# Attention and experts on one core: one ring of hidden tiles, a fourth slot of exponentials, value products in pairs

**Trace summary.** The page is one execution under the profiler, slowest core; times in us unless marked ns, Lnnn a source line. Parts: engine busy times, 40 slices in busy tenths (PEclk is TensorE's granted clock), DMA queues, the critical chain, the costliest instruction groups (busy, mean ns, idle before and its releaser), DMA issues. The chain is left out here.

```text
span 762.5 us, 12242 instructions
## 1 busy us (share of the span) xinstructions
PE 681.3 (89%) x3944; PEld 307.2 (40%) x3944; DVE 550.9 (72%) x1235; ACT 447.7 (59%) x873; POOL 254.9 (33%) x440
## 2 busy tenths in 40 slices
PE   3498998999999999999999999999999999996255
PEld 1242333325434545444345354445344354344124
DVE  7468787887688888886778888877778888312244
ACT  1223675765676757746677858465677766872211
POOL 3435211304123267235223355144232261333301
PEclk9998999999999999999999999999999999998578
DMA  8454232060031334134031414531310500301030
GB/s 201 117 95 83 37 65 48 15 161 6 3 56 26 101 120 98 34 130 71 12 65 47 145 34 82 163 68 22 40 39 22 174 2 6 133 11 35 14 126 14
DMA packets 59535, 51.83 MB, mean 68 GB/s; under 512 B 12080, under 2 KB 55888, under 8 KB 58448
## 3 DMA queue, kind: packets, MB, share of 16 engines
q1 hardware_dynamic: 59472, 51.06, 27.7%
HBM read 39.61 MB, written 8.01 MB: 62 GB/s over the span
## 5 line engine op out<-in xcount | busy, mean ns | idle before, releaser
L981 DVE TENSOR_REDUCE nmx<-psM 128x1 f32<-128x512 f32 (+3 forms) x608 | 377.0, 658 | 87.0 <-PE psM L765 70.0
L670 ACT ACTIVATE pT<-psS 128x512 f32<-128x512 f32 x576 | 317.5, 596 | 158.8 <-PE psS L788 153.3
L765 PE MATMUL psM<-KT,QT 72*128 72x512 bf16 (+3 forms) x768 | 214.2, 337 | 3.6 <-DVE nmx L981 1.9
L788 PE MATMUL psS<-QT,KT 128*128 128x512 bf16 x576 | 195.3, 386 | 3.6 <-ACT pT L670 2.3
L799 PE MATMUL psO<-pT,vx 128*32 128x512 f32 x1152 | 153.7, 606 | 0.0
L597 POOL TENSOR_TENSOR hs<-hg,cb 128x512 f32<-128x512 f32 x63 | 79.4, 1271 | 141.9 <-DVEq L1079 82.7
L765 PEld LDWEIGHTS psM<-KT,QT 72*128 72x128 bf16 x768 | 72.6, 101 | 99.3 <-DVE nmx L981 68.2
L761 PE MATMUL psM<-tri,identb 128*128 128x128 bf16 (+2 forms) x352 | 90.2, 256 | 5.0 <-DVE nmx L981 3.2
L788 PEld LDWEIGHTS psS<-QT,KT 128*128 128x128 bf16 x576 | 56.0, 98 | 76.4 <-ACT pT L670 47.9
L849 PEld LDWEIGHTS psY<-w,hs 128*128 128x128 f32 x512 | 72.5, 196 | 22.3 <-issue 16.0
L849 PE MATMUL psY<-w,hs 128*128 128x128 f32 x512 | 74.6, 281 | 7.2 <-DVE hs L1096 6.3
(11 more groups left out here) (127 smaller groups left out, 558.1 us busy)
## 6 DMA issues: line engine op xcount, KB each, us to landing
cb<-c_scr SPq DMA_DIRECT2D x8, 2304.0 KB, 8.6
QT<-q_scr SPq DMA_DIRECT2D x144, 64.0 KB
q_scr<-qp SPq DMA_DIRECT2D x8, 384.0 KB, 2.5
KT<-KT SPq DMA_DIRECT2D x8, 288.0 KB
o_scr<-osb SPq DMA_DIRECT2D x128, 18.0 KB
xt<-x SPq DMA_DIRECT2D x8, 256.0 KB, 3.5
xr<-x SPq DMA_DIRECT2D x8, 256.0 KB, 3.1
oT<-o_scr SPq DMA_DIRECT2D x8, 256.0 KB, 3.3
```

Source lines behind the costliest of these rows:

```text
L670: nc.scalar.activation(pT[:, n % SLOTS, :, QC * r:QC * (r + 1)], psS[:, r % 2, :].rearrange("p (h t) -> p h t", h=H), ACT.Exp, scale=float ...
L765: m = mm(ps[:, j, :], QT[0:ROW_MAX, h, P * i:P * (i + 1)], KT[0:ROW_MAX, b % 2, 0, lo:hi], start=not diagonal, stop=True, skip_group_check ...
L788: mm(psS[:, r % 2, :].rearrange("p (h t) -> p h t", h=H), KT[:, b % 2, v, P * kt:P * (kt + 1)], QT[:, :, t0:t0 + QC], start=True, stop=Tru ...
L981: v.tensor_reduce(cut[:, heads[0]:heads[-1] + 1], psM[:, n % 2, 0:len(heads) * (hi - lo)].rearrange("p (h k) -> p h k", h=len(heads)), AX. ...
```

**Starting point.**

- time, median of 3 runs (lowest, highest): 767.23 us (762.06, 767.27)
- profiled execution, its time and its span: 764.29 us, 762.5 us
- TensorE matmul busy: 681.3 us, 89%
- VectorE busy: 550.9 us, 72%
- ScalarE busy: 447.7 us, 59%
- GpSimd busy: 254.9 us, 33%
- mean granted clock of TensorE: 0.964

**Reference program.**

```python
# x: (4, 1024, 128) f32; 16 heads of 8; one shared key and value head; 8 experts of 128, top 2
def attention(x):
    q = rope(x @ Wq + bq)            # 16 heads
    k = rope((x @ Wk + bk)[:, :, None, :])   # one head
    v = (x @ Wv + bv)[:, :, None, :]
    att = einsum('bthd,bThd->bhtT', q, k) / sqrt(8)
    att = softmax(where(causal, -inf, att))
    return einsum('bhtT,bThd->bthd', att, v).reshape(B, T, C) @ Wo + bo

def moe(x):
    probs = softmax(x @ router_w)
    combine = top-2 probabilities at their experts, 0 elsewhere
    h = silu(einsum('nd,edf->nef', x, w1))
    routed = einsum('ne,ned->nd', combine, einsum('nef,efd->ned', h, w2))
    gate, up = split(x @ shared_gate_up)
    return routed + sigmoid(x @ shared_gate_w) * ((silu(gate) * up) @ shared_down)

x = x + layernorm(attention(layernorm(x)))
x = x + layernorm(moe(layernorm(x)))
```

**Change tried.**

- `SLOTS`, the number of slots of `pT`, goes from 3 to 4.
- The tiles `th`, `hg`, `hs` (three slots each) and `shd` become one ring `hb` of five slots. The tanh writes a slot; the gate and the weight multiply in place; the tanh waits until the output product of five experts earlier is done.
- The orders of all engines are written anew. On TensorE the 144 `V` items stand in 72 adjacent pairs (before no two were adjacent). In the last unit seven `H` items stand ahead of the first `Y` (before five).
- The input of the units behind the attention gets a stream of its own ("N"), and the units are lists of (sequence, first tile, tiles). Both lists hold the same eight units of four tiles as before, so shapes are unchanged.

```diff
-SLOTS = 3
-NU = 2 * B
+SLOTS = 4
+RING = 5
+A_UNITS = [(b, HT * c, HT) for b in range(B) for c in range(2)]
+O_UNITS = [(b, HT * c, HT) for b in range(B) for c in range(2)]
...
+NU = len(O_UNITS)
...
     "PE": """
-        AAKAKAKAAKMMMMMMTMMMAMMKMMMMMSMSMSMSMMVMMTMAMMAMMKMMTMMMMSSMMSSMSSMVMMSSMAMMSSVMMSSKMSMSVMMTSMSAMMSS
-        VMMSSAMMVKMSMSMSMSMMSMSMSMSVTMMSSVMMSSMSMSVMMSSMSMSVMMSSMSMSVMMSSMSMSMSVMMSSMSMSMSVTMMSSVMMSSMMVMMOM
...
-        YYSVOMMSHMSMSVMMSSYMYMSMSHMMSSVMMSSYMSYSVTSHSSVHSSYYSHSSVSHSSVSHSSVSSSSYYSSVSSHSSVSSYYSSVSSVSSHSSVSS
-        YSYSVSSHYVYHYYYYHYYYYHYYOOOHHOHHHYYHYYHYYHYYHYYHYYYYYYYY""",
+        AAKAKAKAAKMMMMMMTMMMAMMKMMMMMSMSMSMSMMVMMTMAMMAMMKMMTMMMMMMSMSMSMSMSMSMSMSMSVVTMMSSSMSMVMMSSAMMSSK
+        MSMSMSMSVVMMSSAMMSSAMMSSKMSMSVVTMMSSMSMSMSMSMMVVMMAMSMSAMMSSAMSMSVMMSSSMSMSMSMSSMSMVVTMMSSMSMSMSMMOM
...
+        OMMSSOMSMSHMSSYYSSVVOMSMSHMSMSYMSYSHTSSVVSSYYSSHSSYHSSVVSSYHSSYYSHSSSVVSSHSSSHYYSSYYSSVVSSYYSSYYSSHS
+        SVVSSYYSSHSYYVVHYYHYYHYYOOOHHOHHHHHYYYYHYYYYHYYHYYYYYYYY""",
...
-        th = sb("th", [P, SLOTS, BANK])
-        hg = sb("hg", [P, SLOTS, BANK])
-        hs = sb("hs", [P, SLOTS, BANK])
-        shd = sb("shd", [P, BANK])
+        hb = sb("hb", [P, RING, BANK])
...
+        def hidden(u, e):
+            return hb[:, (G * u + e) % RING, 0:P * O_UNITS[u][2]]
+        def weights(e, n):
+            return cb[:, n * e:n * (e + 1), :].rearrange("p i t -> p (i t)")
...
 # GpSimd, weight (VectorE has the same in the last unit)
                 if u != LAST_U:
                     pool.wait_ge(s["cb_done"], after(16 * (u + 1)))
-                    pool.wait_ge(s["ye_ps"], after(k - SLOTS + 1))
                     pool.wait_ge(s["hg_done"], after(k + 1))
-                    pool.tensor_tensor(hs[:, e % SLOTS, :], hg[:, e % SLOTS, :], cb[:, e, :],
-                                       ALU.mult).then_inc(s["hs_done"], 1)
+                    pool.tensor_tensor(hidden(u, e), hidden(u, e), weights(e, n), ALU.mult).then_inc(s["hs_done"], 1)
...
 # ScalarE, tanh
-                    act.wait_ge(s["sg_done"], after(G * u + e - SLOTS + 1))
+                    act.wait_ge(s["ye_ps"], after(G * u + e - RING + 1))
                     act.wait_ge(s["h_written"], after((G + 1) * u + e + 1))
-                    copy(th[:, e % SLOTS, :], hidden_bank(u, e)[0], ACT.Tanh, scale=0.5).then_inc(s["th_done"], 1)
+                    copy(hidden(u, e), hidden_bank(u, e)[0][:, t], ACT.Tanh, scale=0.5).then_inc(s["th_done"], 1)
...
 # VectorE, gate
-                dve.wait_ge(s["hs_done"], after(G * u + e - SLOTS + 1))
                 dve.wait_ge(s["th_done"], after(G * u + e + 1))
-                v.scalar_tensor_tensor(out=dst, in0=th[:, e % SLOTS, :], scalar=1.0, in1=hidden_bank(u, e)[0],
+                v.scalar_tensor_tensor(out=hidden(u, e), in0=hidden(u, e), scalar=1.0, in1=hidden_bank(u, e)[0][:, t],
                                        op0=ALU.add, op1=ALU.mult).then_inc(s["h_read"], 1)
```

More of the change, by code:

```diff
@@ L35 @@
 VW = 32
-SLOTS = 3
-NU = 2 * B
+SLOTS = 4
+RING = 5
+A_UNITS = [(b, HT * c, HT) for b in range(B) for c in range(2)]
+O_UNITS = [(b, HT * c, HT) for b in range(B) for c in range(2)]
+A_BEFORE = [sum(n for _, _, n in A_UNITS[:u]) for u in range(len(A_UNITS) + 1)]
+O_BEFORE = [sum(n for _, _, n in O_UNITS[:u]) for u in range(len(O_UNITS) + 1)]
+A_OF = {(b, i): u for u, (b, i0, n) in enumerate(A_UNITS) for i in range(i0, i0 + n)}
+O_OF = {(b, i): u for u, (b, i0, n) in enumerate(O_UNITS) for i in range(i0, i0 + n)}
+NU = len(O_UNITS)
 LAST_U = NU - 1
@@ L78, in streams @@
             st["V"] += [("V", b, n)] + ([("evac", b, i)] if kt == i else [])
[L79 to L91, removed]
+    for u, (b, i0, n) in enumerate(A_UNITS):
+        st["A"] += [("a_stat", u, 0), ("a_aggr", u, 0)] + [("a_norm", u, i) for i in range(n)]
+        st["A"] += [(x, u, 0) for x in ("a_turn", "a_q", "a_qs", "a_sum", "a_hi", "a_rest", "a_mid", "a_lo", "a_send")]
+        st["K"] += [(x, u, 0) for x in ("a_kv", "a_rope", "a_split", "a_kT", "a_kv_send")]
+    for u, (b, i0, n) in enumerate(O_UNITS):
+        st["O"] += [(x, u, 0) for x in ("o_read", "o_div", "o_inv", "o_dT", "o_aT", "o_proj", "o_st2", "o_ag2")]
+        st["O"] += [("o_n2", u, i) for i in range(n)] + [("o_x1", u, 0), ("o_st3", u, 0), ("o_ag3", u, 0)]
+        st["O"] += [("o_n3", u, i) for i in range(n)]
+        st["O"] += [(x, u, 0) for x in ("o_turn", "o_rt", "o_ex", "o_top", "o_cT", "o_cb")]
+        st["H"] += [("o_h", u, e) for e in range(G + 1)]
+        for e in range(G):
+            st["Y"] += [("o_w", u, e), ("o_y", u, e)] + ([("o_y2", u, e)] if n > 2 else [])
+        st["Y"] += [("o_st4", u, 0), ("o_ag4", u, 0)] + [("o_n4", u, i) for i in range(n)] + [("o_out", u, 0), ("o_store", u, 0)]
     return st
@@ L109 @@
[L109 to L113, removed]
@@ L314, in _, with a_load @@
         def _(sp):
-            def a_load(b, c, used):
-                sp.wait_ge(s["xh_done"], after(HT * (2 * b + c - 1)))
+            def a_load(u, _, used):
+                b, i0, n = A_UNITS[u]
+                sp.wait_ge(s["xh_done"], after(A_BEFORE[max(u - 1, 0)]))
                 sp.sem_inc(s["passed"], 1)
-                sp.dma_start(xt[:, c, :, :], xb[b, c]).then_inc(s[f"x_loaded{c}"], 16)
+                sp.dma_start(xt[:, u % 2, 0:n, :], xb[b, :, i0:i0 + n]).then_inc(s[f"x_loaded{u % 2}"], 16)
             def c_mask(b, par, used):
@@ L337, in load_rest, with a_send @@
                     sp.dma_start(dst, src).then_inc(s["w_loaded"], 16)
-            def a_send(b, c, used):
-                u = 2 * b + c
-                for g in (2 * c, 2 * c + 1):
-                    sp.wait_ge(s[f"q_rows{g}"], after(NQR * b))
-                    sp.sem_inc(s["passed"], 1)
+            def a_send(u, _, used):
+                c = u % 2
+                b, i0, n = A_UNITS[u]
+                if u >= 2:
+                    b2, j0, n2 = A_UNITS[u - 2]
+                    for g in range(j0 // 2, (j0 + n2) // 2):
+                        sp.wait_ge(s[f"q_rows{g}"], after(NQR * (b2 + 1)))
+                        sp.sem_inc(s["passed"], 1)
                 sp.wait_ge(s["q_lo"], after(u + 1))
-                sp.dma_start(q_scr[c].rearrange("a p t -> p a t"), qp[:, c, :, :]).then_inc(s[f"q_sent{c}"], 16)
+                sp.dma_start(q_scr[c].rearrange("a p t -> p a t")[:, :, 0:P * n], qp[:, c, :, 0:P * n]).then_inc(s[f"q_sent{c}"], 16)
             def a_rows(b, g, used):
-                c = g // 2
+                u = A_OF[b, 2 * g]
+                c = u % 2
                 if b == 0:
-                    sp.wait_ge(s["const_v"], after(c + 1))
+                    sp.wait_ge(s["const_v"], after(g // 2 + 1))
                     sp.sem_inc(s["passed"], 1)
@@ L355, in a_rows @@
                     sp.sem_inc(s["passed"], 1)
-                sp.wait_ge(s[f"q_sent{c}"], after(16 * (b + 1)))
+                sp.wait_ge(s[f"q_sent{c}"], after(16 * (u // 2 + 1)))
                 t = slice(QUARTER * g, QUARTER * (g + 1))
-                th_ = slice(QUARTER * (g % 2), QUARTER * (g % 2 + 1))
+                t0 = QUARTER * g - P * A_UNITS[u][1]
                 for a in range(PARTS):
@@ L453, in _ @@
             for c in range(2):
-                sp.wait_ge(s[f"stored{c}"], after(16 * B))
+                sp.wait_ge(s[f"stored{c}"], after(16 * len(O_UNITS[c::2])))
         @block.gpsimd
@@ L505, in o_ag4 @@
[L505 to L511 removed]
+                pool.tensor_scalar(ve, m_v[:, 0:n, 1], EPS, None, ALU.add).then_inc(s[step_sem], 1)
+                pool.tensor_scalar(neg, m_v[:, 0:n, 0], -1.0, None, ALU.mult).then_inc(s[step_sem], 1)
+                pool.wait_ge(s[step_sem], after(3 * u + 2))
@@ new lines, in scale_of, with a_aggr, o_ag2 @@
+                pool.tensor_tensor(rs[:, 0, 0:n], ve, half_pow[:, 0:n], ALU.pow).then_inc(s[step_sem], 1)
+                pool.wait_ge(s[step_sem], after(3 * u + 3))
+                pool.tensor_tensor(rs[:, 1, 0:n], neg, rs[:, 0, 0:n], ALU.mult).then_inc(s[rs_sem], 1)
+            def a_aggr(u, _, used):
+                pool.wait_ge(s["xh_done"], after(A_BEFORE[u]))
+                scale_of(A_UNITS[u][2], A_BEFORE[u], u, mv, veps, rstd, "a_mv", "a_veps", "a_rstd")
+            def o_ag2(u, _, used):
+                pool.wait_ge(s["xh2_done"], after(O_BEFORE[u]))
+                n = O_UNITS[u][2]
+                scale_of(n, 2 * O_BEFORE[u], 2 * u, omv, oveps, orstd, "o_mv", "o_veps", "o_rstd")
@@ new lines, in o_ag3, with o_ag4, a_sum @@
+            def o_ag3(u, _, used):
+                pool.wait_ge(s["yn_done"], after(O_BEFORE[u + 1]))
+                n = O_UNITS[u][2]
+                scale_of(n, 2 * O_BEFORE[u] + n, 2 * u + 1, omv, oveps, orstd, "o_mv", "o_veps", "o_rstd")
+            def o_ag4(u, _, used):
+                pool.wait_ge(s["zn_done"], after(O_BEFORE[u]))
+                scale_of(O_UNITS[u][2], O_BEFORE[u], u, emv, eveps, erstd, "e_mv", "e_veps", "e_rstd")
+            def a_sum(u, _, used):
```

(203 more changed lines are left out.)

426 lines of the change are left out of this document (187 added, 239 removed).

**Estimate beforehand.** The prediction took TensorE as the limit from 100 to 600 us. From 767 us it took 12 for pairs of value products and 2 for the tail, giving 753 us, range 743 to 766.

**After the run.** Run time went up by 0.98%.

| | before | after |
|---|---|---|
| time, median of 10 runs (lowest, highest) | 766.57 us (762.06, 768.76) | 773.5 us (770.93, 776.97) |
| ratio after to before | | 1.0098, 95% interval 1.0075 to 1.0122 |
| profiled span | 762.5 us | 774.4 us |
| TensorE matmul busy | 681.3 us | 678.3 us |
| mean granted clock | 0.964 | 0.959 |

The change made the kernel 1.0% slower. The two traces are of single executions: of 764.29 us before, 2.3 us under the median, and of 776.24 us after, 2.7 us over it. So the terms read from them add up to more than the 6.9 us between the medians. Steps 0, 3, 10 and 21 of each sequence stay single.

The account below looks back on a forecast made before the run.

Parts of the forecast that it names:

- The step that failed: TensorE, busy 99.16 of 100 us, limits from 100 to 600 us, so time saved per item comes off the total.
- loads, widths and arithmetic stay: Whole kernel: the change leaves loads, widths and arithmetic as they were; no time was put on them.
- The saving of a pair: On TensorE, each adjacent pair of value products drops one entry and exit, 0.23 us; taken as 0.2 us, 12 us in all.
- The count of 72 pairs: On TensorE, 144 value products make 72 pairs, of which some 62 lie where TensorE is the limit.
- VectorE's slack absorbs the pairs: During pairs VectorE may idle 0.6 us each; its slack of 17 us in 100 should absorb that, 14 pairs costing 8.
- the contrary case: TensorE waits for maxima or exponentials after each pair, 37 us in 62 pairs; two thirds ends at 779 us; slower by over 1%: 0.10.
- The tail: In the last unit, two more hidden products of 0.85 us ahead of the first output product take off 1.7 us.

**Why the prediction was wrong.**

The prediction was 753 us, 743 to 766; the kernel took 773.5 us against 766.57 us, a ratio of 1.0098 (1.0075 to 1.0122).

**The main cause: two late broadcasts.** Ahead of each output projection stands a chain: the softmax denominators' inverses are stored to DRAM, broadcast back, and multiplied in. In the second and the fourth of the eight units, the new order of the DMA queue issues nine 64 KB transfers of query rows, not needed for 100 us, directly ahead of the 32 KB store of the inverses. The store then landed after 7.5 and 8.0 us, and the broadcast of the inverses was issued 7.6 and 8.1 us after it, where the kernel before has 2.7 and 1.6 us. TensorE stood 4.9 and 4.3 us before the output projection; in each stop its granted clock fell from full to half, 1.2 GHz, and stayed there for 6.8 us. With those transfers moved behind the broadcast, and nothing else changed, the store landed in 2.0 and 1.5 us, both stops and both slow stretches were gone and the kernel took 762.65 us, 10.9 us less, and 0.5% less than before the change (ratio 0.9948, 0.9925 to 0.997). The Trainium skill, in "DMA: Bandwidth & Descriptors", "Queues, rings and completion order", says that descriptors on each DMA engine are consumed in ring order. The trace agrees: the same store took 7.5 us right behind the nine transfers, and 2.0 us with them moved behind the broadcast.

**The step that failed** was the one from TensorE's items to the sum. The prediction held that TensorE is the limit from 100 to 600 us, that "loads, widths and arithmetic stay", and so that what an item saves comes off the time. It put the orders, apart from the pairs, at nothing, without a reason. All of the loss was in the orders: the new tiles, slots and waits with the old orders took 766.39 us, ratio 0.9988 (0.9966 to 1.0009). The loads did stay, but not their places in the queue, and a busy share of 99% before said nothing of whether the next order would feed TensorE as well.

**The saving of a pair was right, in sum too low.** It was put at 0.2 us, 12 us in all, from 0.09 us to enter and 0.14 us to leave a value product. A pair takes 1.85 us to the next item, two single products 1.98 and a second entry of 0.09: 0.22 us, or 14 us in 64 pairs. What TensorE's items lasted beyond the least time of their shape, on either side of a value product, fell from 36.9 to 18.8 us, 18.1 us; the 4 us beyond the 14 were not taken apart, and other waits fall there too, as one of 1.4 us at 120 us in the kernel before. With all 64 pairs split in the changed kernel it took 791.48 us, 18 us more than with them. The count of 72 pairs was wrong, there are 64 and 16 single products.

**That VectorE's slack absorbs the pairs was half right.** With the same 64 pairs put into the old orders on TensorE alone, the kernel took 792.8 us instead of 766.39: 16.7 us were saved at the value products and 35.6 us were lost waiting before the first and the second score products, for maxima and exponentials above all. So the slack of 17 us in 100 did not absorb them by itself; this is the contrary case that the prediction gave at 779 us, TensorE waiting for the other engines after each pair. In the new orders the pairs can be taken apart without any such wait going away: with all of them split, the waits before scores were 53.1 us (53.8 with them). But these are 15.8 us above the 38.0 us of the kernel before, and they stay when the row transfers are moved (54.9 us). That is what the new orders cost beside the DMA queue. It eats most of the 18 us, so that even with the row transfers mended the change is worth 3 to 4 us, not 14. Which part of the new orders makes these 15.8 us was not tried, so this cause stays open; that they are the price of spacing scores around the pairs is a guess.

**The tail** behind the last value product went from 65.5 to 64.0 us. That is close to the 1.7 us forecast for two more hidden products ahead of the last unit's first output product, but by luck. From that output product to TensorE's end it is 13.1 us instead of 14.8, as forecast; but it started 17.9 us after the unit's first hidden product instead of 16.7, which gives back 1.2 us. Another 1.0 us was gained ahead of the last unit's hidden products, a part of the tail from which five halves of output products, 2.2 us of work, had been moved.

**What to carry to other kernels.**

When a change rewrites the order of work, price the DMA queue's order as well: look at each small transfer that a chain waits for, and at what stands right ahead of it. Where one engine is busy 99% of the time, a stop costs its length and then the slow clock behind it, and a local saving comes off the time only if the other engines can still feed it across the longer item (here the pairs in the old orders could not be fed). A pattern that pays in one order (18 us here) can cost more than it saves in another (26 us here), so try it together with the order that it is meant for.

**What the runs showed of the hardware.**

- Two value products of four 32-row strips each, back to back, take 1.85 us to the next item against 1.98 for two apart, and one entry of 0.09 us is saved too: changing between full-width matmuls and strips costs 0.23 us for the way there and back (0.09 in, 0.14 out).
- In a stop of TensorE of 4.9 us, at full clock before it, the granted clock fell to 0.50 (1.2 GHz) and stayed there up to 257.3 us; the projection and a pair ran at about half speed in it (3.32 us for the pair instead of 1.85).
- A 32 KB store landed in 2.0 us, and in 7.5 us right behind nine transfers of 64 KB whose issue alone took 3.2 us; at the second place it was 1.5 and 8.0 us.
